# One perceiver layer with a routed MoE on Trainium2: the residual add of each expert tile on GpSimd instead of VectorE, and TensorE's table reads inside the loop

### What does this kernel compute?

```python
# x: (16, 64, 512), ctx_1024: (16, 1601, 256), all float32
x = x + xattn(_layernorm(x), ctx_1024, ...)   # 16 heads of 32, a main and a 16-row second context
x = x + attn(_layernorm(x), ...)              # causal, 16 heads, 4 kv heads
x = x + moe_forward(_layernorm(x), ...)

def moe_forward(x, w_gate_router, w_gate_proj, w_up_proj, w_down_proj):   # E = 8, F = 192, TOP_K = 2
    scores = jnp.einsum('bsd,ed->bse', x, w_gate_router)
    topk_scores, topk_idx = jax.lax.top_k(scores, TOP_K)
    topk_probs = jax.nn.softmax(topk_scores, axis=-1)
    weights = jnp.sum(topk_probs[..., None] * jax.nn.one_hot(topk_idx, E, dtype=x.dtype), axis=-2)
    gate = jnp.einsum('bsd,efd->bsef', x, w_gate_proj)
    up = jnp.einsum('bsd,efd->bsef', x, w_up_proj)
    hidden = jax.nn.silu(gate) * up
    return jnp.einsum('bsef,edf,bse->bsd', hidden, w_down_proj, weights)
```

### What does the change do?

The add `total = y + rows` moves from VectorE's program to GpSimd's, between the two indirect scatters. GpSimd's wait for the previous tile's first scatter moves ahead of this tile's first scatter. The spare rows that unserved rows go to become fewer. TensorE reads tile 0's table entry ahead of the loop and that of tile j+1 inside the loop, after the transposes of j+1, where before it read all 23 ahead of the loop.

```diff
--- before.py
+++ after.py
@@ -2158,12 +2158,15 @@
                 for j in range(TILES):
                     n = j % 2
                     pool.wait_ge(s["y"], j + 1)
+                    if j:
+                        pool.wait_ge(s[f"first{1 - n}"], 16 * ((j + 1) // 2))
                     nc.gpsimd.indirect_dma_start(
                         io["out"][:, :], bass.IndirectOffsetOnAxis(ap=at_first[:, j:j + 1], axis=0),
                         y[:, n, :], None).then_inc(s[f"first{n}"], 16)
+                    if j >= 2:
+                        pool.wait_ge(s[f"second{n}"], 16 * (j // 2))
+                    nc.gpsimd.tensor_tensor(total[n], y[:, n, :], rows[:, j % XB, 0:D], ALU.add).then_inc(s["total"], 1)
                     pool.wait_ge(s["total"], j + 1)
-                    if j:
-                        pool.wait_ge(s[f"first{1 - n}"], 16 * ((j + 1) // 2))
                     nc.gpsimd.indirect_dma_start(
                         io["out"][:, :], bass.IndirectOffsetOnAxis(ap=at_second[:, j:j + 1], axis=0),
                         total[n], None, compute_op=ALU.add).then_inc(s[f"second{n}"], 16)
@@ -2280,12 +2283,6 @@
                     nc.vector.tensor_tensor(h_lo[:, j % 2], psum[:, HT + j % 2, 0:2 * P].rearrange("p (k t) -> p k t", k=2),
                                             h_hi[:, j % 2].bitcast(F32), ALU.subtract).then_inc(s["hlo"], 1)
 
-                def add_rows(j):
-                    dve.wait_ge(s["y"], j + 1)
-                    if j >= 2:
-                        dve.wait_ge(s[f"second{j % 2}"], 16 * (j // 2))
-                    nc.vector.tensor_tensor(total[j % 2], y[:, j % 2, :], rows[:, j % XB, 0:D], ALU.add).then_inc(s["total"], 1)
-
                 def low(e):
                     dve.wait_ge(s["whi"], e + 1)
                     nc.vector.tensor_tensor(block(e, 1), raws[ORDER[e]], block(e, 0).bitcast(F32), ALU.subtract)\
@@ -2312,12 +2309,9 @@
                     if 0 < j and j + 1 < TILES:
                         x_low(j + 1)
                     h_low(j)
-                    if j:
-                        add_rows(j - 1)
                     for e in range(2, E_):
                         if AFTER[e] == j:
                             low(e)
-                add_rows(TILES - 1)
 
             @blk.tensor
             def _(pe):
@@ -2368,11 +2362,12 @@
                     route_product(g, pe, psum, last, u)
                 route_ranks(g, pe, psum, last)
                 pe.wait_ge(s["tables"], 1)
-                held = [steer(j) for j in range(TILES)]
+                held = [steer(0)]
                 turn(0)
                 for j in range(TILES + 1):
                     if j + 1 < TILES:
                         turn(j + 1)
+                        held.append(steer(j + 1))
                     if j < TILES:
                         gate_up(j, held[j][0], held[j][2])
                     if j:
@@ -2500,7 +2495,7 @@
         "experts": np.concatenate([gate_up, wd[:, 0:P]], 2),
         "wd_rest": np.concatenate([wd[:E_ // 2, P:F], wd[E_ // 2:, P:F]], 1).swapaxes(0, 1),
         "blank": np.stack([np.concatenate([np.zeros((P, D), f32)] + [np.broadcast_to(v, P)[:, None].astype(f32) for v in
-                                           (SPARE + (n + 4) * P + rows, SPARE + n * P + rows, 0, 0, -1, -1, 0, 0)], 1)
+                                           (SPARE + rows, SPARE + (n + 1) * P + rows, 0, 0, -1, -1, 0, 0)], 1)
                            for e in range(E_ + 1) for n in (e % 2 * 2, e % 2 * 2 + 1)]).reshape(E_ + 1, 2 * P, ROW),
         "route": np.concatenate([(rows[:, None] < rows[None]).astype(f32)]
                                 + [np.broadcast_to(v, (P, v.shape[-1])).astype(f32) for v in
@@ -2510,7 +2505,7 @@
     arrays = {f"in_{k}": np.ascontiguousarray(v) for k, v in arrays.items()}
     nc = bacc.Bacc("TRN2", target_bir_lowering=False, num_devices=1)
     io = {k[3:]: nc.dram_tensor(k, v.shape, F32, kind="ExternalInput").ap() for k, v in arrays.items()}
-    io["out"] = nc.dram_tensor("out_dram", (SPARE + 8 * P, D), F32, kind="ExternalOutput").ap()
+    io["out"] = nc.dram_tensor("out_dram", (SPARE + 5 * P, D), F32, kind="ExternalOutput").ap()
     io["slots"] = nc.dram_tensor("slots_dram", (SLOT_ROWS, ROW), F32, kind="Internal").ap()
     io["shift"] = nc.dram_tensor("shift_dram", (B, 2 * PAIRS, P), F32, kind="Internal").ap()
     io["vd"] = nc.dram_tensor("vd_dram", (B * DCA, D), F32, kind="Internal").ap()
```

### What did one profiled run look like?

One profiled execution on the slowest core, in us unless ns is written; L12 is line 12 of the kernel. 1 busy time (PEld: TensorE's weight loads), 2 busy tenths in 40 slices (PEclk: granted clock), 3 DMA queues, 4 the chain that ended last, 5 costly groups with the idle time before them and its releaser, 6 DMA issues. The chain is left out here.

```text
span 1507.8 us, 41426 instructions
## 1 busy us (share of the span) xinstructions
PE 1418.5 (94%) x15666; PEld 1187.4 (79%) x15666; DVE 859.2 (57%) x2005; ACT 776.4 (51%) x1567; POOL 483.4 (32%) x537
## 2 busy tenths in 40 slices
PE   6789999999999999999999999999999899973796
PEld 3378888888888888888888888888888777653696
DVE  7746555645655565555555555655554356655764
ACT  2345555555565565555556555655555232333653
POOL 3333333333333333333333333333332001111455
PEclk9989999999999999999999999999999999995999
DMA  7042110210210120111111110210100100004887
GB/s 249 20 154 74 32 30 16 90 30 16 65 55 17 30 90 16 31 44 62 30 30 69 37 30 16 90 30 16 61 29 2 60 2 29 29 30 165 227 178 139
DMA packets 38936, 91.22 MB, mean 61 GB/s; under 512 B 8135, under 2 KB 11722, under 8 KB 37258
## 3 DMA queue, kind: packets, MB, share of 16 engines
q1 hardware_dynamic: 31904, 72.38, 14.6%
q0 software_dynamic: 6432, 16.32, 4.8%
q10 hardware_dynamic: 434, 0.08, 0.0%
HBM read 71.93 MB, written 36.01 MB: 72 GB/s over the span
## 5 line engine op out<-in xcount | busy, mean ns | idle before, releaser
L1088 POOL TENSOR_TENSOR ksq<-kc 128x512 f32<-128x512 f32 x200 | 208.0, 1040 | 423.7 <-DVE kc L1133 421.8
L1133 DVE TENSOR_TENSOR kc<-psum,bk_sb 128x512 f32<-128x512 f32 x200 | 138.3, 691 | 236.5 <-PE psum L107 236.0
L990 ACT COPY v_sb<-psum 128x512 f32<-128x512 f32 x192 | 112.5, 586 | 279.4 <-PE psum L107 279.4
L1004 ACT ACTIVATE probs<-psum 128x1024 f32<-128x1024 f32 x208 | 200.9, 1023 | 75.4 <-PE psum L1279 75.2
L1081 POOL TENSOR_TENSOR y_lo<-y_sb,y_hi 128x256 fp32r<-128x256 f32 x190 | 139.3, 733 | 232.5 <-ACT y_hi L963 232.5
L1279 PE MATMUL psum<-qbd,k 64*128 64x128 f32 x3328 | 211.8, 278 | 0.0
L1296 PEld LDWEIGHTS psum<-v_sb,probs 128*64 128x64 f32 x6144 | 186.9, 138 | 18.2 <-issue 18.2
L1139 DVE TENSOR_REDUCE kss<-ksq 128x16 f32<-128x512 f32 x200 | 136.5, 682 | 111.2 <-POOL ksq L1088 111.2
L1296 PE MATMUL psum<-v_sb,probs 128*64 128x33 f32 x6144 | 197.6, 224 | 0.0
L1279 PEld LDWEIGHTS psum<-qbd,k 64*128 64x128 f32 x3328 | 193.3, 188 | 4.3 <-issue 0.2
L107 PE MATMUL psum<-wk_hi,y_hi 128*128 128x512 f32 x400 | 176.8, 442 | 11.1 <-issue 9.0
(11 more groups left out here) (265 smaller groups left out, 1977.7 us busy)
## 6 DMA issues: line engine op xcount, KB each, us to landing
y_sb<-in_y SPq DMA_DIRECT2D x48, 512.0 KB, 3.7
slots_dram<-in_blank SPq DMA_DIRECT2D x9, 2080.0 KB
expert_raw<-in_experts SPq DMA_DIRECT2D x8, 1024.0 KB, 7.0
x_sb<-slots_dram SPq DMA_DIRECT2D x23, 260.0 KB, 3.1
x_sb<-in_x SPq DMA_DIRECT2D x1, 1536.0 KB, 10.7
wq<-in_wq SPq DMA_DIRECT2D x4, 256.0 KB, 5.5
xa_wo<-in_wo SPq DMA_DIRECT2D x1, 1024.0 KB, 12.1
y_tail<-in_y_tail SPq DMA_DIRECT2D x8, 128.0 KB, 22.0
```

The lines of the kernel that those rows point to most:

```text
L1004: nc.scalar.activation(probs[:, buf(u), :], psum[:, bank:bank + 2, :].rearrange("p a n -> p (a n)"), ACT.Exp, scale=SCALE).then_inc(s["ex" ...
L1088: nc.gpsimd.tensor_tensor(sq[:, buf(n)], kc[:, buf(n)], kc[:, buf(n)], ALU.mult).then_inc(s["ksq"], 1)
L1133: nc.vector.tensor_tensor(kc[:, buf(n)], psum[:, K_BANK, :], g.bk[:], ALU.add).then_inc(s["kb"], 1)
```

### What were the times without the change?

| | |
|---|---|
| Time before, median of 3 runs | 1509.77 us (1505.75 to 1511.01) |
| Profiled execution, its own time | 1509.77 us |
| Its span in the profile | 1507.8 us |
| Mean granted clock of TensorE, share of full speed | 0.976 |
| PE busy | 1418.5 us (94%) |
| DVE busy | 859.2 us (57%) |
| ACT busy | 776.4 us (51%) |
| POOL busy | 483.4 us (32%) |

### What did the forecast say?

GpSimd, or TensorE with its bubble, was to set about 4.5 us per expert tile; -4.8 + 3.6 + 1.0 + 0.5 gave about +0.3 us, no measurable change: 1510 us, range 1502.5 to 1516.5.

### Faster or slower?

Slower: a run takes 0.62% more time than it did.

The changed kernel is slower: 1517.16 us median of 15 runs (1512.16 to 1519.4), against 1507.12 us for the kernel before beside it (1504.06 to 1514.01). The ratio is 1.0062, 95% interval 1.0049 to 1.0076. In the last stage the changed kernel's profile shows three things that answer to the rows of before.

What follows compares the result with a forecast made beforehand.

Steps and rivals of the forecast that it cites:

- no change: Whole kernel: time within 0.3% of the kernel before, chance 0.55; faster had 0.2, slower 0.25.
- The opening gain: Start of the expert stage: one table read ahead of the loop instead of 23 starts it up to 4.8 us earlier.
- The add's duration and the period: Steady expert tiles: add 1.04 us on GpSimd, cycle 4.35 to 4.65; period about 4.5 us, 14 times 0.26 is +3.6.
- The hand-overs: GpSimd's cycle, around the add: 0.1 and 0.3 us, or 0.3 us each for a cycle of up to 4.65.
- The last add: End of the expert stage: the last tile's add lies on the final chain, +1.0 us.
- The waits for landings: GpSimd, expert stage: first scatter waits for the previous one's landing; 2.1 us in one group before, +0.5 us allowed.
- The read in each tile: TensorE, between transposes and gate product: 0.67 us read partly hidden under the transposes, bubble 0.1 to 0.4 us.
- the way to the other side: TensorE's loop: read not hidden, period 4.9 us, +9.4 us plus 1.0 less 4.8, 1515.4 us; slower had 0.25.

### Why the forecast of no change was wrong

The main cause: in the steady part of the expert stage one engine, GpSimd, now does in a row the first scatter, the add, the second scatter, and in some tiles the wait for the previous first scatter to land. Fifteen tile periods took 71.8 us where they had taken 62.5, +9.3 us: 4.7 us is what the moved add measured by itself, and 4.0 us is what three late landings added to their periods. With the moved wait put back the slowdown fell from 0.63 to 0.26%, with the add given back to VectorE from 0.62 to 0.29%; with the table reads put back ahead of the loop it rose to 0.91%. GpSimd is not the only limit close by. With the wait put back fifteen periods still took 69.3 us, and with the add given back or the reads alone moved 72.9 us, each time because TensorE with its read in every tile then set the pace. So the changed kernel's steady part is no longer than that of these last two kernels, which lost less. What they have over it is the front, from the last routing table to the eighth tile's first scatter, 3.3 to 4.1 us shorter, and the tail, from the last tile's first scatter to the end, about 1 us shorter: they kept more of the gain at the opening.

The prediction was a sum of four terms, +0.3 us in all: -4.8 for the opening, +3.6 for a period of 4.5 instead of 4.24 us, +1.0 for the last add, +0.5 for waits on landings. It forecast 1510 us in a range up to 1516.5, with 0.55 for no change; measured were 1517.16 us and a slowdown of 0.62%. In the stage's profile the terms came out as -3.6 for what was left of the opening at the eighth tile, +4.7 for the period, +0.9 for the last add, +4.0 for landings in the steady part and 0.6 for the rest, +6.6 us. The medians differ by 10.0 us; the other 3.4 us are not in the stage.

- **The opening gain, -4.8 us.** The mechanism was right: the 23 reads ahead of the loop held TensorE, and the first transposes came 5.4 us sooner after the last table. With the reads alone moved the eighth tile's scatter kept all of it (6.9 us sooner). In the changed kernel only 3.6 us of it were left there, 1.2 us less than forecast. GpSimd stood waiting for landings while the experts loaded, 2.05, 1.29 and 3.10 us before three of the first scatters, and three second scatters took it 3.34 to 3.39 us instead of 1.58. What of the lost gain is due to either is not shown, as the granted clock at the opening differs between the profiles as well (0.51 between 1378 and 1390 us in the kernel before, 0.58 in the changed one, 1.00 with the add back on VectorE, whose front was 7.7 us shorter in spite of landing waits of 4.52, 2.79 and 3.82 us).
- **The add's duration and the period.** The add takes 1.30 us on GpSimd, not the 1.04 read from its 128x512 product; that one has the same tensor for both inputs, which may be the reason but was not tested. The hand-overs were shorter than allowed, 0.02 and 0.28 us, so the cycle is 0.98 + 0.02 + 1.30 + 0.28 + 1.58 + 0.30 = 4.46, and 4.47 was measured where about 4.5 was forecast. This term held: with the add alone moved the steady part took 15 periods of 4.48 us and grew by 4.7 us, against +3.6 forecast. It held partly by luck, as the longer add and the shorter hand-overs cancelled, and it left out 1.2 us: the last period, 3.28 us before, is a full GpSimd cycle now. The Trainium skill, GPSIMD Engine Reference, section "3. Performance versus the Vector engine", has an fp32 two-input add of 2048 elements at 1.96 times VectorE's time on GpSimd; 1296 ns against 683 for 512 elements here is 1.9, and the trace agrees.
- **The last add, +1.0 us.** From the last tile's first scatter to the end it took 0.9 us more.
- **The waits for landings, +0.5 us: this step failed.** Three waits of 1.38, 1.59 and 1.89 us fell into the steady part and made periods of 5.55, 5.77 and 6.06 us out of 4.47, +4.0 us; others fell into the first tiles. The allowance was taken from one group of the kernel before, 2.1 us, where its three groups had 6.9 us together, and from a place of the wait that gave each landing more time: it stood ahead of the second scatter, not ahead of the next first one. That the moved wait does it was shown: with the old spare rows in both, putting the wait back took fifteen periods from 71.3 to 69.3 us, the stage from 152.8 to 148.0 us, the slowdown from 0.63 to 0.26% and all landing waits of the first scatters from 10.5 to 1.1 us. The wait moved by itself costs too, 0.43% in four executions. That wait and add cost more together than apart shows only with the reads in the loop: the reads alone made the kernel 0.38% slower, reads and add 0.26%, reads and wait 0.29%, all three 0.62%; with the reads ahead of the loop 0.34% and 0.43% became 0.91%, no clear excess over their sum. The fewer spare rows have no measurable part in it: with the old ones the kernel was as slow (0.63%).
- **The read in each tile, a bubble of 0.1 to 0.4 us.** In the changed kernel it was 0.35 us (1.09 against 0.74 between two weight loads of TensorE), hidden behind GpSimd: with the reads in the loop and with them ahead of it fifteen periods took 71.8 and 71.7 us. With the wait put back the same 0.35 us were in the open. With the reads alone moved it was 0.6 to 1.0 us in all but one of the steady tiles, fifteen periods grew by 10.4 us, and that ate the whole opening gain; there the way to the other side that the prediction named, a read not hidden at all and a period of 4.9 us, is what happened (4.86). The Trainium skill, DMA: Bandwidth & Descriptors, section "Latency and other measured facts", gives about 600 ns as the floor of a `tensor_load`. If a table read here is one, the 15.4 us over 23 reads in the kernel before, 0.67 us each, agree.

What stays open: why the same instructions of TensorE lose mostly 0.35 us per tile when the add is on GpSimd and 0.6 to 1.0 us when it is on VectorE (both kernels of the second kind show it). No row tells what the sequencer does in that time. Nor is it shown why giving the add back to VectorE won 0.33%: the steady part was no shorter, and the shorter front is that of one profile with a higher granted clock at the opening. And the moved wait alone gave a ratio of 1.0043, but only 2.4 us in the stage of its one profile, which was of its fastest execution.

### What carries over to other kernels?

When a wait for a landing is moved to an earlier place, compare the landing times with the period less what lies between landing and next issue: here 4.47 us less 0.77 against landings of up to 5.3 us. Idle time of the engine can absorb such a wait, so do not fill it in the same step: the 1.35 us of idle time per tile went to the add. And if an engine's pace is undone and little is won, look for the next engine at nearly the same pace, here TensorE with its read at 4.6 to 4.9 us against GpSimd's 4.8. Take the duration of an operation on another engine from a row with as many different inputs if there is one: the row of the same shape gave 1.04 us for what took 1.30. A register read that is put into a loop to shorten a prologue costs its time in every iteration once its engine sets the pace; with 0.35 to 1.0 us in each of 22 iterations the 5.4 us saved are soon spent. Where another engine sets the pace it costs nothing, and the saving stays (0.62 against 0.91% here).

### What did the hardware show beyond that?

Small operations of VectorE took longer beside GpSimd's add. In the changed kernel the 128x1 operation `moe_second` took 565 ns in the mean against 214 before, and single ones ended just as the add did (1457.31 and 1457.29 us):

```profile
1455.31 2.00 DVE L2256 SCALAR_TENSOR_TENSOR moe_second<-x_sb,route_table_expert 128x1 f32<-128x1 f32 x1
1455.99 1.30 POOL L2168 TENSOR_TENSOR moe_total<-route_y,x_sb 128x512 f32<-128x512 f32 x1
```

The other way round, GpSimd needed 3.39 us for the descriptors of a scatter, otherwise 1.58, while VectorE split a weight block:

```profile
1393.45 2.41 DVE L2288 TENSOR_TENSOR experts<-expert_raw,experts 128x2048 fp32r<-128x2048 f32 x1 [1.38 <-ACT experts L2179]
1393.98 3.39 POOL L2170 DMA_INDIRECT out_dram<-x_sb,moe_at_second  x1 [0.28 <-POOL x_sb L2168]
```

The Trainium skill, SBUF — State Buffer, section "SBUF: two separate sides", calls the port pair that VectorE and GpSimd share an exclusive lock, held for the whole instruction by whichever starts first, also between a VectorE operation with two SBUF inputs and a GpSimd operation that reads SBUF. The second pair of rows agrees, if the writing of descriptors counts as such an operation: the scatter started 0.53 us after the split and ended 1.51 us behind the split's end, about its usual time. The first pair shows only the common end: the VectorE operation started 0.68 us before the add, while GpSimd wrote a first scatter's descriptors.

What these waits cost was not measured by itself. The run with the longest ones (`moe_second` 1406 ns in the mean, and five second scatters of 3.34 to 3.39 us; add on GpSimd, the wait not moved) was among the least slow, so they are not the main cause. They are not free: a cycle of GpSimd with such a scatter is 6.23 us, in that run 1393.54 to 1399.77.
